# A quantised graph layer on one core: a fifth gathered row tile, TensorE transposes for all tiles, and lists of columns made at another place

## The chip, the cores and the metric

One Trainium2 chip, one core of it. The metric is the device time of the one launch in microseconds (us). The kernel before was run three times beside its profile: 136.32, 136.76 and 142.32 us, median 136.76.

## The reference, cut to what matters

N = 2048 nodes with D = 512 features; `adj` is 2048 x 2048 and sparse (the diagonal and about one in a thousand of the rest).

```python
h = relu(layernorm(x))
hq = round(min(h / act_alpha, 1) * 15)               # integers 0..15
wq = round(clip((w - mean(w)) / std(w) / wgt_alpha, -1, 1) * 7)   # integers -7..7
support = relu((hq @ wq) * act_delta * wgt_delta)    # 2048 x 512
sq = round(min(support / act_alpha2, 1) * 15)        # integers 0..15
x = x + (adj / s) @ sq * s * support_delta           # the large product
h = relu(layernorm(x))
x = x + L1_gnn(h, adj, ...)                          # attention over the places where adj is exactly 1
```

In the second layer everything is masked but the diagonal and the places where `adj == 1`; with no such place the attention is the identity and the layer adds `h`. The kernel counts such places in `adj`, and a general branch runs only when there are any; with these inputs it doesn't run.

## The kernel before

Everything goes by row tiles of 128 nodes, t = 0..15. It has one instruction stream for each engine (`sync`, `scalar`, `gpsimd`, `vector`, `tensor`), written out by hand, with semaphores between them; the order of the work is the order of the code.

**The first phase** (to about 61 us) makes the quantised support `sup` tile by tile. VectorE takes the statistics of x (`stats`, `normalise`), GpSimd makes from them the negative mean, the inverse root and their product (`centre`, `inverse_root`, L786: `nm`, `rs`, `nb`), ScalarE rounds to integers (`round_h`), the tile is transposed, VectorE bounds it to 0..15 (`bound_hT`, L1055), TensorE multiplies by the weights (`support`, L1361), ScalarE applies relu and scale (`relu_sup`) and VectorE writes the result twice, as f16 `sup_h` and as 32-bit `sup` (`quantise_sup`, L1059 and L1060). The transposes of tiles 0 to 5 are TensorE's (`transposes`, L1347); those of tiles 6 to 15 are DMA transposes on SP's queue (L462), `TURN = 6` being the border.

In the same phase the products of row tiles 0 to 3 are summed as `sup` arrives: `aggregate_first(j)` multiplies the j-th 128 columns of four row tiles by `sup` tile j. `adj` is held as a sum of two parts: `hi` is its f16 rounding (ScalarE, `split_piece`), `lo` the remainder (`lo_of_piece`), so each step has four f16 matmuls with `hi` (L1374) and four 32-bit ones with `lo` (L1379). The 20 `lo` pieces of the first five chunks are shared out by `POOL_LO`: GpSimd makes piece 0 and pieces 10 to 19 (L755), VectorE the rest (L1066). In GpSimd's stream the pieces from 10 stand behind the whole loop over the statistics. TensorE's iteration j has `support(j-1)`, half of `aggregate_first(j-2)`, the transposes of tile j (j < 6) and the other half.

**The second phase** runs row tiles 4 to 15 to their end, one after the other on TensorE. A *dense* tile takes 16 f16 and 16 32-bit matmuls (`aggregate`, L1435 and L1441) and a whole split by ScalarE (`split_hi`) and VectorE (`split_lo`, L1115). A *picked* tile (`SPARSE = (9, 11, 13, 15)`) takes only the columns in which it has anything: in the first phase VectorE reduces each half tile to the largest magnitude in each column (`flag_half`, L1072; eight halves), then `list_values` and two TensorE transposes (`list_members`, standing behind the 16 f16 matmuls of tile 4) give a list of node numbers for each tile, six rounds of `find` sort out up to 48 of them in each of 8 spans, `find_places` makes row numbers, and the lists go through DRAM to turn them (`turn_lists` on SP, L432 and L435). GpSimd then issues for each picked tile three indirect DMAs for the columns of `adj` (`gather_rows`, L824) and three for the rows of `sup` (`gather_sup`, L836), and behind each group one or more inverse roots (`second_root`, L743). ScalarE rounds and widens what arrived (`split_high`, `widen` L583), VectorE takes the remainder (`split_rest`, L1110), and TensorE needs eight matmuls (`aggregate_picked`, L1409 to L1418).

Behind each tile VectorE adds the product to x and takes statistics (`residual`, L1260), GpSimd the root, ScalarE the relu (`relu2`, L589), VectorE the result (`result`, L1122), SP the store. The last tile goes in two halves (`last_residual`, L1271; `last_result`).

## Time and profile before

| what | us |
|---|---|
| three runs: lowest, median, highest | 136.32, 136.76, 142.32 |
| the profiled execution, its own time | 135.41 |
| its span from first to last instruction | 133.6 |
| PE busy | 115.9 (87%) |
| VectorE (DVE) busy | 113.2 (85%) |
| ScalarE (ACT) busy | 96.2 (72%) |
| GpSimd (POOL) busy | 69.6 (52%) |

The span is 1.8 us shorter than the execution's own time. In the rows of a timeline the first column is the start of an instruction in us from the span's start, the second how long it took; a bracket at the end says how long the engine had been idle before it and what released it. On VectorE the next instruction can start some 0.08 us before the end of the one before.

### The profile page before, as it was taken

To read this page: it belongs to the slowest core of one execution; us is meant where nothing else is said; L and a number is where in the kernel's file an instruction comes from. 1 tells how busy PE (TensorE), PEld (TensorE's weight loads), DVE (VectorE), ACT (ScalarE), POOL (GpSimd) and SP (SyncE) were. 2 spreads that over 40 slices of the span, in tenths; PEclk is the share of its full clock that TensorE was granted. 3 is DMA by queue.
4 is the path that set the end of the run, shared out by engine and by line. 5 is a ranking of instruction groups with operands and counts; after the bars stand their busy time and mean duration, and the time that the engine had idled before them with its cause. 6 is when DMAs were issued, how large, how long until landed. Compare 5 with 4: busy or idle time off the path is not lost.

```text
span 133.6 us, 1932 instructions
## 1 busy us (share of the span) xinstructions
PE 115.9 (87%) x558; PEld 70.1 (52%) x558; DVE 113.2 (85%) x249; ACT 96.2 (72%) x145; POOL 69.6 (52%) x104
## 2 busy tenths in 40 slices
PE   0299999969997699999999999999999999999700
PEld 0296445535644165545666656574856757648500
DVE  0689989939987987994999999999949999999990
ACT  3668967677749979756999997989708789936200
POOL 2464534143860753994000078997897897880120
PEclk9999999999999999999999999999999999999965
DMA  4999999997599999999896489715815333426423
GB/s 124 358 422 341 421 416 391 355 231 203 117 302 344 173 241 315 346 385 417 258 373 244 36 348 417 285 39 180 270 45 193 104 121 117 135 79 235 159 73 99
DMA packets 18288, 32.45 MB, mean 243 GB/s; under 512 B 7841, under 2 KB 10658, under 8 KB 16738
## 3 DMA queue, kind: packets, MB, share of 16 engines
q1 hardware_dynamic: 15730, 24.29, 54.5%
q10 hardware_dynamic: 1584, 5.64, 13.1%
q0 software_dynamic: 960, 2.36, 6.2%
q8 instruction: 6, 0.10, 0.3%
q14 instruction: 8, 0.07, 0.3%
HBM read 24.66 MB, written 6.30 MB: 232 GB/s over the span
## 4 chain that ended last, share of the span: by engine, by line
POOL 25%; DVE 24%; issue 21%; PE 8%; ACT 8%; DMA 4%; DVEq 0%; ACTq 0%; POOLq 0%
POOL narrow L836 7%; DVE st L1015 6%; POOL lo L755 6%; POOL raw L824 5%; POOL rs L743 4%; PE acc L1361 4%; DVE ring L1122 4%; DVE x_sb L1260 4%; DMA h_iT<-h_i 3%; ACT z_sup L567 2%; ACT hi L525 2%; DVE lo L1115 2%; ACT junk L540 2%; PE acc L1374 2%; PE acc L1379 2%
## 5 line engine op out<-in xcount | busy, mean ns | idle before, releaser
L1441 PE MATMUL acc<-sup,lo 128*128 128x512 f32 x128 | 32.0, 402 | 0.0
L1435 PE MATMUL acc<-sup_h,hi 128*128 128x512 f16 x128 | 29.0, 380 | 0.0
L1441 PEld LDWEIGHTS acc<-sup,lo 128*128 128x128 f32 x128 | 24.0, 188 | 5.7
L540 ACT ACTIVATE junk<-raw,below 128x2048 uint8<-128x2048 f32 x12 | 23.9, 1993 | 0.4
L1379 PE MATMUL acc<-sup,lo 128*128 128x512 f32 x64 | 21.7, 450 | 0.3 <-DVE sup L1060 0.3
L824 POOL DMA_INDIRECT raw<-adj_g,at_sb x12 | 11.9, 993 | 18.3 <-DMA at_sb<-at_d 15.2
L1435 PEld LDWEIGHTS acc<-sup_h,hi 128*128 128x128 f16 x128 | 11.9, 98 | 15.4 <-issue 2.2
L1015 DVE BATCH_NORM_STATS2 st<-x_sb 128x6 f32<-128x512 f32 x29 | 19.4, 685 | 0.4
L1361 PE MATMUL acc<-w_q,h_qT 128*128 128x512 bf16 x64 | 16.4, 381 | 3.1 <-DVE h_qT L1055 3.0
L836 POOL DMA_INDIRECT narrow<-sup_d,at_sb x12 | 16.9, 1412 | 3.7 <-issue 3.7
L743 POOL TENSOR_TENSOR rs<-ve,minus_half 128x2 f32<-128x2 f32 (+2 forms) x16 | 14.3, 895 | 6.4 <-DVE ve L1025 6.1
L1374 PE MATMUL acc<-sup_h,hi 128*128 128x512 f16 x64 | 17.1, 380 | 0.5 <-DVE sup_h L1059 0.5
L1115 DVE TENSOR_TENSOR lo<-raw,hi 128x2048 fp32r<-128x2048 f32 x7 | 16.0, 2282 | 1.8 <-ACT hi L532 1.8
L532 ACT ACTIVATE hi<-raw 128x2048 f16<-128x2048 f32 x7 | 13.3, 1907 | 4.7 <-PE acc L1379 2.4
L755 POOL TENSOR_TENSOR lo<-raw,hi 128x512 fp32r<-128x512 f32 x11 | 13.3, 1221 | 5.9 <-ACT hi L525 5.9
L567 ACT ACTIVATE z_sup<-acc,cn 128x512 int16<-128x512 f32 x16 | 10.9, 681 | 7.2 <-PE acc L1361 7.2
L1379 PEld LDWEIGHTS acc<-sup,lo 128*128 128x128 f32 x64 | 12.0, 189 | 4.4 <-DVE sup L1060 0.9
L559 ACT ACTIVATE h_i<-x_sb,nb,rs 128x512 int16<-128x512 f32 x14 | 11.1, 807 | 2.8 <-POOL nb L786 2.6
L589 ACT ACTIVATE ring<-x_sb,mv 128x512 f32<-128x512 f32 x15 | 10.0, 711 | 3.7 <-DVE ve L1025 2.6
L525 ACT ACTIVATE hi<-raw 128x512 f16<-128x512 f32 x20 | 12.3, 618 | 0.0
L1122 DVE SCALAR_TENSOR_TENSOR ring<-ring,rs,x_sb 128x512 f32<-128x512 f32 x15 | 10.6, 749 | 2.0 <-POOL rs L743 2.0
L583 ACT ACTIVATE wide<-narrow 128x1536 fp32r<-128x1536 f16 x4 | 5.9, 1487 | 7.3 <-DMA narrow<-sup_d,at_sb 7.3
(117 smaller groups left out, 153.5 us busy)
## 6 DMA issues: line engine op xcount, KB each, us to landing
raw<-adj_t SPq DMA_DIRECT2D x11, 1024.0 KB, 5.5
raw<-adj_t ACTq DMA_DIRECT2D x8, 512.0 KB, 6.0
out<-ring SPq DMA_DIRECT2D x15, 256.0 KB
x_sb<-x SPq DMA_DIRECT2D x3, 1024.0 KB, 14.2
sup_d<-sup_h SPq DMA_DIRECT2D x4, 512.0 KB
w_sb<-weight SPq DMA_DIRECT2D x4, 258.0 KB, 4.0
raw<-adj_t ACTq DMA_DIRECT2D x1, 1024.0 KB, 5.6
x_sb<-x SPq DMA_DIRECT2D x1, 512.0 KB, 5.8
```

Of the source, the lines that this page charges most:

```text
L540: nc.scalar.activation(junk[:, :], raw[:, k % RAW, :], ACT.Relu, bias=below[:, :], accum_out=screen[:, k:k + 1]).then_inc(screened, 1)
L743: nc.gpsimd.tensor_tensor(rs[:, a:a + m], ve[:, a:a + m], minus_half[:, 0:m], ALU.pow).then_inc(r_ready, 1)
L755: nc.gpsimd.tensor_tensor(lo[:, k % PARTS, cols], raw[:, k % RAW, cols], hi[:, k % PARTS, cols], ALU.subtract).then_inc(lo_by_pool, 1)
L824: nc.gpsimd.indirect_dma_start(picked(n)[:, j * P:(j + 1) * P], None, adj_g, bass.IndirectOffsetOnAxis(ap=at_sb[:, 0, n * BLOCKS + j:n * B ...
L836: nc.gpsimd.indirect_dma_start(narrow[:, n, j * D:(j + 1) * D], None, sup_d, bass.IndirectOffsetOnAxis(ap=at_sb[:, 1, n * BLOCKS + j:n * B ...
L1015: return nc.vector.bn_stats(st[:, t, :], x_sb[:, t, :])
L1115: nc.vector.tensor_tensor(lo[:, k % PARTS, :], raw[:, k % RAW, :], hi[:, k % PARTS, :], ALU.subtract).then_inc(lo_ready, 1)
L1361: ins = nc.tensor.matmul(ps_S[j % 2][:, :], h_qT[:, j % 2, k * P:(k + 1) * P], w_q[:, k, :], start=(k == 0), stop=(k == KD - 1))
L1374: nc.tensor.matmul(acc[t][:, :], part(hi, k % PARTS, at), sup_h[:, j, :], start=(j == 0), stop=False)
L1379: ins = nc.tensor.matmul(acc[t][:, :], part(lo, k % PARTS, at), sup[:, j, :], start=False, stop=(j == T - 1))
L1435: nc.tensor.matmul(bank[:, cols], part(hi, k % PARTS, j), sup_h[:, j, cols], start=(j == 0), stop=False)
L1441: ins = nc.tensor.matmul(bank[:, cols], part(lo, k % PARTS, j), sup[:, j, cols], start=False, stop=(j == T - 1))
```

## The change

- `SPARSE` gets a fifth picked tile, 14, which was dense. The buffers for picked tiles stay at four sets (`TAKEN = 4`), so tile 15's gathers and its own columns (`load_own(4)`, on SP ahead of the store of tile 6) wait until tile 9 has been multiplied.
- All tiles are transposed by TensorE; the DMA transposes are gone, and with them `TURN`, `h_iT` and `h_turned`.
- The two reductions of the fifth tile make ten `flag_half`; they start one tile sooner. `lo` pieces 8 and 9 go from VectorE to GpSimd, piece 8 standing ahead of the statistics of tiles 14 and 15 in GpSimd's stream and piece 9 behind them.
- `list_members` stands behind five f16 matmuls of tile 4 in place of 16; `find` comes before `split_lo(5)`; the last `match_replace` comes behind `find_places`; the lists are turned on ScalarE's queue (`store_lists`, `load_lists`) around `split_hi(6)`.
- The late orders on ScalarE and VectorE and the groups of `second_roots` are written anew.

```diff
-SPARSE = (9, 11, 13, 15)
+SPARSE = (9, 11, 13, 14, 15)
...
-    POOL_LO = [0] + list(range(10, 4 * (GT + 1)))
+    WIDE, TAKEN = 2, 4
+    POOL_LO = [0] + list(range(8, 4 * (GT + 1)))
...
-        second_roots = [(0, GT), (4, 4), (8, 2), (10, 2)] + [(t, 1) for t in range(12, T)]
+        second_roots = [(0, GT), (4, 3), (7, 1), (8, 2), (10, 2)] + [(t, 1) for t in range(12, T)]
...
-            for j in range(TURN, T):
-                wait_h(sp, j)
...
-                sp.dma_start_transpose(h_iT[:, j % SLOTS, :, :], h_i[:, j % SLOTS, :]).then_inc(h_turned[j % SLOTS], 16)
...
             for t in range(T - 1):
+                if t == 6:
+                    load_own(4)
                 store(t)
...
+            def store_lists():
+
+                act.wait_ge(found_ready, 2)
+                act.dma_start(at_d.rearrange("y (q s) -> q y s", s=PICKED), found_at[0:S * LISTS, :, :]).then_inc(at_out, 16)
...
             screen_ones(2)
             screen_ones(3)
+            store_lists()
+            split_hi(6)
+            load_lists()
...
             for n in range(EARLY + 1, FIRST + 1):
                 a, m = first_ln[n - 1]
+                if a == 14:
+
+                    lo_of_piece(POOL_LO[1])
                 centre(n, a, m)
...
-            for p in POOL_LO[1:]:
+            for p in POOL_LO[2:]:
                 lo_of_piece(p)
...
+                if n >= TAKEN:
+                    wait_used(pool, n - TAKEN)
                 for j in range(BLOCKS):
                     nc.gpsimd.indirect_dma_start(
...
+            for n in range(S):
+                gather_rows(n)
+                gather_sup(n)
+                second_root(n)
...
             list_values()
-            split_lo(5)
             take_members()
             for r in range(PICKED // 8):
                 find(r)
-            find_places()
+            split_lo(5)
...
+            split_rest(4)
             result(10)
             result(11)
-            count_row()
+            residual(14)
             result(12)
+            last_residual(T - 1)
             result(13)
-            residual(14)
-            last_residual(T - 1)
             result(14)
             dve.wait_ge(last_var, 1)
...
-                    if t == GT:
-                        list_members()
+                        if t == GT and j == 4:
+                            list_members()
...
-                if j < TURN:
+                if j < T:
                     aggregate_first(j - 2, range(GT // 2))
                     transposes(j)
```

In GpSimd's stream of before, the statistics of tiles 12 and 13 (`nm`, `rs`, `nb`), those of tiles 14 and 15, and then the `lo` pieces from 10 (128x512 each):

```order
L728 TENSOR_SCALAR nm<-mv 128x2
L743 TENSOR_TENSOR rs<-ve,minus_half 128x2
L786 TENSOR_TENSOR nb<-nm,rs 128x2
L728 TENSOR_SCALAR nm<-mv 128x2
L743 TENSOR_TENSOR rs<-ve,minus_half 128x2
L786 TENSOR_TENSOR nb<-nm,rs 128x2
L755 TENSOR_TENSOR lo<-raw,hi 128x512 x10
```

The same place in the stream of the changed kernel:

```order
L726 TENSOR_SCALAR nm<-mv 128x2
L741 TENSOR_TENSOR rs<-ve,minus_half 128x2
L787 TENSOR_TENSOR nb<-nm,rs 128x2
L726 TENSOR_SCALAR nm<-mv 128x2
L741 TENSOR_TENSOR rs<-ve,minus_half 128x2
L787 TENSOR_TENSOR nb<-nm,rs 128x2
L753 TENSOR_TENSOR lo<-raw,hi 128x512
L726 TENSOR_SCALAR nm<-mv 128x2
L741 TENSOR_TENSOR rs<-ve,minus_half 128x2
L787 TENSOR_TENSOR nb<-nm,rs 128x2
L753 TENSOR_TENSOR lo<-raw,hi 128x512 x11
```

One `lo` (piece 8) has come between the two groups of statistics, and eleven in place of ten stand behind the second group, piece 9 the first of them.

GpSimd's stream of before at the gathers: each group is three gathers of `adj_g` into `raw`, three of `sup_d` into `narrow`, then inverse roots.

```order
L824 DMA raw<-adj_g,at_sb 128x128 x3
L836 DMA narrow<-sup_d,at_sb 128x512 x3
L743 TENSOR_TENSOR rs<-ve,minus_half 128x2
L824 DMA raw<-adj_g,at_sb 128x128 x3
L836 DMA narrow<-sup_d,at_sb 128x512 x3
L743 TENSOR_TENSOR rs<-ve,minus_half 128x2
L743 TENSOR_TENSOR rs<-ve,minus_half 128x1 x3
L862 TENSOR_TENSOR rs<-mv,minus_half 128x1
```

The changed kernel, from the group of tile 13 on:

```order
L829 DMA raw<-adj_g,at_sb 128x128 x3
L841 DMA narrow<-sup_d,at_sb 128x512 x3
L741 TENSOR_TENSOR rs<-ve,minus_half 128x1
L829 DMA raw<-adj_g,at_sb 128x128 x3
L841 DMA narrow<-sup_d,at_sb 128x512 x3
L741 TENSOR_TENSOR rs<-ve,minus_half 128x2
L829 DMA raw<-adj_g,at_sb 128x128 x3
L841 DMA narrow<-sup_d,at_sb 128x512 x3
L741 TENSOR_TENSOR rs<-ve,minus_half 128x2
L741 TENSOR_TENSOR rs<-ve,minus_half 128x1 x3
L860 TENSOR_TENSOR rs<-mv,minus_half 128x1
```

A group of six gathers has been added, and the roots of tiles 10 and 11, 12, 13 and 14 (the row of 128x2 and the three of 128x1 behind the last group) stand behind it.

VectorE in before from the last reductions (`most`) to the first maximum of `find`:

```order
L1059 TENSOR_SCALAR sup_h<-z_sup 128x512
L1060 TENSOR_SCALAR sup<-z_sup 128x512
L1072 TENSOR_REDUCE most<-raw 128x8
L1080 SCALAR_TENSOR_TENSOR value<-most,node 128x64
L1083 TENSOR_REDUCE beyond<-most 128x1
L1115 TENSOR_TENSOR lo<-raw,hi 128x2048
L1088 CAST members<-acc 32x256
L1094 MAX found<-members 32x8
```

In the changed kernel:

```order
L1052 TENSOR_SCALAR sup_h<-z_sup 128x512
L1053 TENSOR_SCALAR sup<-z_sup 128x512
L1065 TENSOR_REDUCE most<-raw 128x8 x2
L1073 SCALAR_TENSOR_TENSOR value<-most,node 128x80
L1076 TENSOR_REDUCE beyond<-most 128x1
L1081 CAST members<-acc 40x256
L1096 MAX found<-members 40x8
```

Two reductions stand behind the last `sup` in place of one, and the `lo` of 128x2048 (tile 5's dense split) no longer stands ahead of the cast that takes the lists from PSUM.

## Rows read from the trace of the kernel before

**Rows 1.** The page, chain of work that ended last, by engine.

```profile
POOL 25%; DVE 24%; issue 21%; PE 8%; ACT 8%; DMA 4%; DVEq 0%; ACTq 0%; POOLq 0%
```

**Rows 2.** Timeline of POOL, 60 to 134 us: gathers and roots.

```profile
77.15 1.24 POOL L824 DMA_INDIRECT raw<-adj_g,at_sb  x1 [15.25 <-DMA at_sb<-at_d]
...
82.47 2.61 POOL L836 DMA_INDIRECT narrow<-sup_d,at_sb  x1 [0.30 <-issue]
...
108.03 1.07 POOL L743 TENSOR_TENSOR rs<-ve,minus_half 128x2 f32<-128x2 f32 x1
109.30 1.02 POOL L824 DMA_INDIRECT raw<-adj_g,at_sb  x1 [0.20 <-issue]
110.62 0.95 POOL L824 DMA_INDIRECT raw<-adj_g,at_sb  x1 [0.30 <-issue]
...
116.73 0.96 POOL L836 DMA_INDIRECT narrow<-sup_d,at_sb  x1 [0.30 <-issue]
```

**Rows 3.** Timeline of ACT: widening of tile 15's gathered rows.

```profile
119.48 1.49 ACT L583 ACTIVATE wide<-narrow 128x1536 fp32r<-128x1536 f16 x1 [2.18 <-DMA narrow<-sup_d,at_sb]
```

**Rows 4.** Timeline of PE: first phase, first dense tile, last tiles.

```profile
22.47 1.04 PE L1361 MATMUL acc<-w_q,h_qT 128*128 128x512 bf16 x4
...
23.59 0.80 PE L1379 MATMUL acc<-sup,lo 128*128 128x512 f32 x2
...
25.37 1.04 PE L1361 MATMUL acc<-w_q,h_qT 128*128 128x512 bf16 x4
...
55.92 1.04 PE L1361 MATMUL acc<-w_q,h_qT 128*128 128x512 bf16 x4
...
61.04 3.63 PE L1435 MATMUL acc<-sup_h,hi 128*128 128x512 f16 x16
...
114.92 0.39 PE L1409 MATMUL acc<-sup_h,high 128*128 128x512 f16 x1
...
116.73 3.63 PE L1435 MATMUL acc<-sup_h,hi 128*128 128x512 f16 x16
...
123.86 0.28 PE L1409 MATMUL acc<-sup_h,high 128*128 128x256 f16 x1
```

**Rows 5.** Timeline of DVE, 22 to 62 us.

```profile
24.67 0.43 DVE L1055 TENSOR_SCALAR h_qT<-acc 128x512 bf16<-128x512 int16 x1
...
25.21 0.42 DVE L1060 TENSOR_SCALAR sup<-z_sup 128x512 fp32r<-128x512 int16 x1
...
40.69 0.29 DVE L1055 TENSOR_SCALAR h_qT<-h_iT 128x512 bf16<-128x512 int16 x1 [1.24 <-DMA h_iT<-h_i]
...
41.59 0.68 DVE L1066 TENSOR_TENSOR lo<-raw,hi 128x512 fp32r<-128x512 f32 x1
...
43.20 0.23 DVE L1030 TENSOR_SCALAR ve<-mv,cn 128x2 f32<-128x2 f32 x1
...
55.94 1.38 DVE L1060 TENSOR_SCALAR sup<-z_sup 128x512 fp32r<-128x512 int16 x1
...
59.86 1.21 DVE L1072 TENSOR_REDUCE most<-raw 128x8 f32<-128x1024 f32 x1
```

**Rows 6.** Timeline of POOL: first `lo` piece behind the statistics.

```profile
44.76 1.15 POOL L755 TENSOR_TENSOR lo<-raw,hi 128x512 fp32r<-128x512 f32 x1
```

**Rows 7.** Timeline of DVE, 62 to 134 us: lists, a split, the end.

```profile
65.53 0.41 DVE L1088 CAST members<-acc 32x256 f32<-32x256 bf16 x1
...
71.73 0.23 DVE L1101 TENSOR_SCALAR found_at<-found,base 32x48 int32<-32x48 f32 x1
...
81.98 2.28 DVE L1115 TENSOR_TENSOR lo<-raw,hi 128x2048 fp32r<-128x2048 f32 x1
...
122.68 1.44 DVE L1122 SCALAR_TENSOR_TENSOR ring<-ring,rs,x_sb 128x512 f32<-128x512 f32 x2
124.06 0.75 DVE L1260 SCALAR_TENSOR_TENSOR x_sb<-acc,cn,x_sb 128x512 f32<-128x512 f32 x1
...
125.86 0.47 DVE L1271 SCALAR_TENSOR_TENSOR x_sb<-acc,cn,x_sb 128x256 f32<-128x256 f32 x1
```

## What I predict, and why

> **What bounds the kernel now.** I read the page's chain of work that ended last first, then the timelines of the four engines in the order in which that chain runs through them. By busy time TensorE looks like the bound. The chain says otherwise: GpSimd has the largest share of it, a quarter of the span [rows 1]. GpSimd does nothing from 62 us until the lists are back from DRAM at 77.15 and then issues gathers, one after the other, until 116.73 + 0.96 = 117.69 [rows 2]. The reader is to see three things there. A gather takes 0.95 us and 0.30 pass before it, so 1.27 each; a root with its gap takes 109.30 - 108.03 = 1.27; and some gathers take much longer, as the 2.61 us of the one at 82.47. That one was issued while VectorE ran a 2.28 us subtraction from 81.98 to 84.26, and it ended 0.8 us behind it [rows 2, 7]. Four groups and three roots so take 117.69 - 77.15 = 40.54 us, in which five such subtractions lie, one for each of the dense tiles 7, 8, 10, 12 and 14, the one shown being the first.
>
> Two paths meet at tile 15. TensorE reaches it at 123.86 [rows 4]. Its gathered rows are widened from 119.48 to 120.97 [rows 3], 3.3 us behind the last gather's end, so they are early by about 3 us. A change that takes time from TensorE but adds time to GpSimd has those 3 us and what it gains ahead of 77.15; beyond that the end is GpSimd's.
>
> **TensorE's part.** A dense tile costs 123.86 - 116.73 = 7.13 us, a picked one 116.73 - 114.92 = 1.81 [rows 4]. Tile 14 so takes 5.3 us off TensorE. An iteration of the first phase with its four transposes takes 25.37 - 22.47 = 2.90 us [rows 4]; ten more of them put `support(15)` at 25.37 + 10 x 2.90 = 54.4, if nothing waits, against 55.92 now. The DMA transposes cost more in waits than TensorE's cost in work, so this alone gains 1.5 us (from 0 to 1.5, as VectorE is nearly as full: reading a transposed tile from PSUM takes 0.43 us, 24.67, against 0.29 from SBUF, 40.69 [rows 5]).
>
> **The `lo` pieces 8 and 9.** Here I expect the new waits. TensorE needs piece j in the second part of `aggregate_first(j)`, two iterations behind the transposes of tile j. In the iteration that begins at 22.47 the 32-bit part begins at 23.59, 1.1 us in, and the transposed tile is read at 24.67, 2.2 us in [rows 4, 5]. So piece 9 is wanted 2.90 + 1.1 - 2.2 = 1.8 us behind the read of transposed tile 10, and piece 8 is wanted 2 x 2.90 + 1.1 - 2.2 = 4.7 us behind the read of tile 8.
>
> Piece 9 stands on GpSimd behind the statistics of tiles 14 and 15, and VectorE makes their variance in the same turn as it reads tile 10. Now that takes from 40.69 to 43.20 + 0.23, 2.74 us; less the `lo` piece it no longer makes (0.68 at 41.59, 0.6 from start to start), plus 0.14 for PSUM: 2.3 us [rows 5]. From there to the end of GpSimd's next `lo` piece it is 44.76 + 1.15 - 43.43 = 2.5 us now [rows 5, 6]. Piece 9 is ready 4.8 us behind the read and TensorE waits 2.9 us. Piece 8 stands behind the statistics of tiles 12 and 13: the same 2.74 + 0.14 (VectorE still makes a `lo` piece in that turn), plus one reduction that now stands between (1.21 at 59.86, 1.1 from start to start), plus 2.5: 6.5 us, wanted at 4.7, so a wait of 1.8. Both together 4.7 us, with 54.4 gives 59.1 for `support(15)`: 3.2 us later than now. The ends are 0 (both pieces hidden) and 7 (both waits half as long again); behind them wait the rest of TensorE's phase and with it every later reduction.
>
> **The lists.** The last reduction begins at 59.86 now [rows 5]; later by 3.2 us and with one more reduction ahead, it ends at 59.86 + 3.2 + 1.1 + 1.2 = 65.4. The list's transposes no longer wait for 16 matmuls, nor the cast for a whole split: I put the cast at 66.0, 0.6 us behind (an estimate, three short operations; from 0.4 to 1.5). From the cast to the first row numbers it is 71.73 - 65.53 = 6.2 us now, less the last replacing, half of a round of 1.0: 5.7. From there to the first gather it is 77.15 - 71.73 = 5.4 [rows 2, 7], and I see nothing that shortens it: ScalarE's queue has the same two transfers, and `split_hi(6)`, 1.9 us, fits into the first one's flight. First gather at 66.0 + 5.7 + 5.4 = 77.1. The 4.5 us that the new order of the lists gains are eaten by the first phase and the two reductions: no change at 77.15.
>
> A cost that I leave to the range: VectorE's writes of `sup` take 0.42 us alone (25.21) but 1.38 at 55.94 [rows 5], while GpSimd makes `lo` pieces. With GpSimd making two more, up to two such waits of 1 us can come on or go off the way to the last reduction.
>
> **The gathers.** A fifth group adds 6 x 1.27 = 7.6 us and a root 1.3; one subtraction of VectorE (tile 14's) goes, and with it a stretch of 2.61 - 0.95 = 1.6. The last gather ends at 77.1 + 40.5 + 7.6 + 1.3 - 1.6 = 125.0 against 117.69: 7.3 us later. The ends are 4 (two more of the holds gone) and 9.5. The wait for tile 9's buffer costs nothing: that tile is multiplied by 100, the fifth group begins near 117.
>
> Here a rule of the Trainium skill speaks for a shorter sum. "SBUF — State Buffer", section "Who interferes with whom", tells that a VectorE `tensor_tensor` did not stall a DMA issued from GpSimd in a probe, and infers that making descriptors needs only the write side of the port that the two engines share; the same section says that a VectorE instruction with two SBUF inputs does contend with a GpSimd instruction that reads SBUF. By the probe the four holds left would go; by 82.47 they stay, since the gather was held. I go by the row.
>
> **The tail.** VectorE's last orders now depend on GpSimd twice. The roots of tiles 10 and 11 stand behind the fifth group: 125.0 + 1.1 = 126.1. `result(10)` and `result(11)` follow, 1.44 us as at 122.68: 127.5; `residual(14)`, which takes 125.86 - 124.06 = 1.8 now: 129.3; `result(12)`: 130.0. `last_residual`, at 125.86 now [rows 7], begins then. By the other branch, 125.0 + 3.3 puts the widened rows at 128.3 and TensorE's first half near 128.8, so VectorE's queue ends last, 4.1 us later than now. Between the last statistics and the last result stands one more `result`, 0.7 us. The sum is 4.8 us.
>
> TensorE reaches tile 15 at 123.86 + 3.2 - 5.3 = 121.8 plus half a microsecond for the list: its saving is real and hidden, because the rows come at about 126.8.
>
> The profiled execution took 135.41 us, the median of the runs is 136.76, 1.0% more. 135.41 + 4.8 = 140.2, times 136.76 / 135.41, makes **141.6 us**.
>
> **The rivals.**
>
> *Pieces 8 and 9 in time.* If GpSimd gets the variances earlier than I count, the first phase gains 1.5 us, the lists are back 4.7 us earlier, at 72.4, and the last gather ends at 120.3. The end is then where it is now: 4.8 - 4.7 = 0.1, so 136.9. For it speaks that GpSimd is idle for long stretches there; against it that it is idle because it waits for VectorE's variance, whose place in VectorE's stream doesn't move ahead. The rule above ends in the same place by another way. Without four holds of 1.6 us the last gather ends near 118.6, the widened rows come at 121.9, and TensorE with tile 15 at 122.3 sets an end that is 0.5 to 1 us earlier than now with the extra `result` counted: 136.
>
> *Faster: TensorE sets the end.* Its place is GpSimd's first gather, and its price the 5.3 us of tile 14 with the 1.5 of the transposes. TensorE would reach tile 15 at 123.86 - 6.8 = 117.1 and the end would come 6.1 us earlier: 130.5. It decides at the last gather's end: 3.8 us before tile 15 is wanted, so at 113.3, with a first gather at 65.4. Half of it, still over 2%, needs a first gather near 69.5. For it speaks that TensorE is full from 61 us on; against it that even the lists' own chain of 5.7 + 5.4 us behind a reduction that can't end before 60 leaves 71 as the earliest start.
>
> *Slower still.* The waits at `lo` pieces come out longer, two writes of `sup` more are held, and a gather more: 4.8 + 3 = 7.8, so 144.6. Another road leads there: TensorE stands idle before tile 15, and it is seen in no row here what clock it has after such a gap.
>
> **How the numbers follow.** Forecast 0.55, slower still 0.20, pieces in time (with the rule's way) 0.20, faster 0.05. About 2% (2.7 us) is what a measurement of this kernel can tell from no change, so the first two are slower by more than that, 0.75; 0.20 within it; 0.05 faster. The range that leaves out 2 in 10 goes from 138.0, between the pieces in time and the forecast's lower end, to 145.5, just above the slower case; the forecast alone has 139.5 to 143.6.
>
> **What would show it.** In the profile of the changed kernel: TensorE waits for GpSimd's `lo` in `aggregate_first(8)` and `aggregate_first(9)`, 1.8 and 2.9 us; tile 4 begins near 64; the first gather stands at 77, not before 75; thirty gathers end near 125; TensorE waits several us for tile 15's rows; VectorE's results of tiles 10 and 11 wait for GpSimd's root. It is wrong if the first gather stands before 73, if gathers are closer than 1.27 us, or if TensorE has no gap ahead of tile 15.

## The result and the profile after

| | before | after |
|---|---|---|
| median of runs on the same chip, us | 137.16 (136.2 to 142.32, 10 runs) | 144.78 (141.37 to 146.59, 10 runs) |
| profiled execution, its span | 135.41, 133.6 | 142.88, 141.1 |
| TensorE busy | 115.9 (87%) | 115.6 (82%) |
| GpSimd busy | 69.6 (52%) | 76.5 (54%) |

The ratio is 1.0396, interval 1.0328 to 1.0464: the change is slower. All ratios here are of the fast runs alone (those within 1.5% of their kernel's fastest; 5 of the changed kernel's 12 executions), so this one lies below the ratio of the medians above, 1.056. The forecast was 141.6 us, and 140.2 for the profiled execution, which took 142.88.

First the chain of work that ended last, by engine, in the kernel after, to be held against [rows 1].

```profile
POOL 30%; PE 24%; issue 17%; DVE 15%; DMA 2%; ACT 2%; DVEq 0%; POOLq 0%
```

GpSimd's share has grown from 25 to 30%, and TensorE's from 8 to 24%, since the chain now runs through TensorE in most of the first phase. TensorE's timeline there (answers to [rows 4]):

```profile
38.11 1.04 PE L1354 MATMUL acc<-w_q,h_qT 128*128 128x512 bf16 x4 [0.46 <-DVE h_qT L1048]
...
40.41 0.70 PE L1372 MATMUL acc<-sup,lo 128*128 128x512 f32 x2 [0.83 <-POOL lo L753]
...
46.06 0.70 PE L1372 MATMUL acc<-sup,lo 128*128 128x512 f32 x2 [2.51 <-POOL lo L753]
...
59.37 1.04 PE L1354 MATMUL acc<-w_q,h_qT 128*128 128x512 bf16 x4
...
64.42 1.25 PE L1428 MATMUL acc<-sup_h,hi 128*128 128x512 f16 x5
```

The two new waits for GpSimd's `lo` are there, 0.83 us for piece 8 and 2.51 for piece 9; `support(15)` is at 59.37 and tile 4 at 64.42, 3.4 us behind [rows 4]. VectorE's last reductions, the cast and the first row numbers follow (answers to [rows 5, 7]):

```profile
63.24 2.33 DVE L1065 TENSOR_REDUCE most<-raw 128x8 f32<-128x1024 f32 x2
...
66.30 0.42 DVE L1081 CAST members<-acc 40x256 f32<-40x256 bf16 x1 [0.23 <-PE acc L1383]
...
72.04 0.24 DVE L1088 TENSOR_SCALAR found_at<-found,base 40x48 int32<-40x48 f32 x1
```

In spite of 3.4 us more of first phase, the row numbers are only 0.3 us later than in [rows 7]: the new order of the lists has made up the rest. What comes now it does not. The first fence is ScalarE's queue in the kernel after, the second SP's in the same kernel, the third SP's in the kernel before, the fourth busy times by stage in the kernel after: the stretch and its length, the busy us and the instructions of PE, PEld (TensorE's weight loads), DVE, ACT and POOL, then the granted clock, the busy share of the DMA engines and GB/s.

```profile
72.47 0.55 ACTq L569 DMA_DIRECT2D at_d<-found_at  x1
...
76.35 1.16 ACTq L575 DMA_DIRECT2D at_sb<-at_d  x2
```

```profile
68.74 13.55 SPq L413 DMA_DIRECT2D raw<-adj_t  x4
```

```profile
72.15 0.34 SPq L432 DMA_DIRECT2D at_d<-found_at  x1
74.28 0.93 SPq L435 DMA_DIRECT2D at_sb<-at_d  x2
```

```profile
72.00:74.00 2.00, 2.00 (x11) 0.81 (x10) 1.93 (x7) 0.87 (x1) 0.00 (x0) 1.00 1.03 430
74.00:76.00 2.00, 2.00 (x11) 1.10 (x10) 2.00 (x2) 1.13 (x2) 0.00 (x0) 1.00 0.72 282
```

The store of the lists is issued at 72.47 and the loads that bring them back at 76.35, 3.9 us later; before it was 2.1. Between them the DMA engines are loaded (a busy share of 1.03 and then 0.72, where the kernel before had 0.15 in both stretches) with the 1 MB loads of dense tiles that SP issued from 68.74 on. In the kernel before SP itself carried the lists and came to the next loads only at 75.38.

GpSimd's gathers, the first, those that took over 1.3 us and the last, and the roots behind them (answers to [rows 2]):

```profile
79.44 1.24 POOL L829 DMA_INDIRECT raw<-adj_g,at_sb  x1 [14.19 <-DMA at_sb<-at_d]
...
86.00 2.12 POOL L841 DMA_INDIRECT narrow<-sup_d,at_sb  x1 [0.30 <-issue]
...
90.70 2.31 POOL L829 DMA_INDIRECT raw<-adj_g,at_sb  x1 [0.30 <-issue]
...
99.16 2.97 POOL L829 DMA_INDIRECT raw<-adj_g,at_sb  x1 [0.19 <-issue]
...
107.48 2.30 POOL L841 DMA_INDIRECT narrow<-sup_d,at_sb  x1 [0.30 <-issue]
...
113.12 1.38 POOL L829 DMA_INDIRECT raw<-adj_g,at_sb  x1 [0.30 <-issue]
...
125.52 0.95 POOL L841 DMA_INDIRECT narrow<-sup_d,at_sb  x1 [0.30 <-issue]
126.48 2.00 POOL L741 TENSOR_TENSOR rs<-ve,minus_half 128x2 f32<-128x2 f32 x3
```

From the first gather's start to the last one's end it is 47.03 us, where 40.54 were needed for four groups. Five gathers are held. Four of them were issued under one of the four subtractions of a dense tile that VectorE still makes in this stretch; the short one, at 113.12, was issued under `split_rest`, a subtraction of 0.68 us that began at 113.00. Two of the dense ones:

```profile
85.02 2.28 DVE L1111 TENSOR_TENSOR lo<-raw,hi 128x2048 fp32r<-128x2048 f32 x1
...
89.89 2.29 DVE L1111 TENSOR_TENSOR lo<-raw,hi 128x2048 fp32r<-128x2048 f32 x1 [0.79 <-issue]
```

86.00 + 2.12 = 88.12 is 0.82 us behind the end of the subtraction (85.02 + 2.28), 90.70 + 2.31 = 93.01 is 0.83 behind the other's (89.89 + 2.29).

The end, on TensorE, on VectorE, and by stage:

```profile
121.63 0.88 PE L1411 MATMUL acc<-wide,rest 128*128 128x512 f32 x3
125.18 0.28 PE L1402 MATMUL acc<-sup_h,high 128*128 128x256 f16 x1 [2.67 <-ACT high L557]
128.22 0.82 PE L1405 MATMUL acc<-narrow,high 128*128 128x256 f16 x3 [2.76 <-DMA narrow<-sup_d,at_sb]
...
129.74 1.01 PE L1411 MATMUL acc<-wide,rest 128*128 128x256 f32 x3 [0.48 <-ACT wide L564]
...
131.85 0.84 PE L1411 MATMUL acc<-wide,rest 128*128 128x256 f32 x3
```

```profile
127.32 1.42 DVE L1118 SCALAR_TENSOR_TENSOR ring<-ring,rs,x_sb 128x512 f32<-128x512 f32 x2 [0.89 <-POOL rs L741]
128.65 0.75 DVE L1251 SCALAR_TENSOR_TENSOR x_sb<-acc,cn,x_sb 128x512 f32<-128x512 f32 x1
...
131.13 0.48 DVE L1262 SCALAR_TENSOR_TENSOR x_sb<-acc,cn,x_sb 128x256 f32<-128x256 f32 x1
...
132.73 0.48 DVE L1262 SCALAR_TENSOR_TENSOR x_sb<-acc,cn,x_sb 128x256 f32<-128x256 f32 x1 [0.41 <-PE acc L1411]
...
135.71 0.88 DVE L1129 SCALAR_TENSOR_TENSOR ring<-ring,rs,x_sb 128x256 f32<-128x256 f32 x2
```

```profile
120.00:126.00 6.00, 2.79 (x12) 1.19 (x10) 5.66 (x18) 2.73 (x3) 4.48 (x6) 1.00 0.46 146
126.00:128.00 2.00, 0.00 (x0) 0.00 (x0) 1.11 (x3) 0.00 (x0) 1.98 (x4) 0.82 0.37 119
128.00:134.00 6.00, 3.99 (x17) 3.09 (x17) 5.35 (x15) 3.32 (x4) 1.48 (x3) 0.50 0.37 134
```

TensorE is done with tile 14 at 122.5 and then stands for the rows of tile 15: 2.67 us, 2.76 and 0.48. From 128 on its granted clock is 0.50, the lower of the two levels. VectorE's results of tiles 10 and 11 wait for the root behind the fifth group, `last_residual` begins at 131.13 (125.86 in [rows 7]), and its second half waits 0.41 us for TensorE. VectorE ends at 136.59, and the span 4.5 us behind it, 3.45 before.

### The profile page after: what moved, and what is told of

It is laid out like the page before. It is cut to its first block, busy times and chain, and to the rows that moved or that the text cites. A ratio compares the mean times of both kernels' runs of the same rounds, so it can differ in the third digit from the quotient of the medians.

```text
span 141.1 us, 1990 instructions
## 1 busy us (share of the span) xinstructions
PE 115.6 (82%) x574; PEld 68.9 (49%) x574; DVE 114.0 (81%) x249; ACT 93.9 (67%) x143; POOL 76.5 (54%) x116
## 4 chain that ended last, share of the span: by engine, by line
POOL 30%; PE 24%; issue 17%; DVE 15%; DMA 2%; ACT 2%; DVEq 0%; POOLq 0%
POOL raw L829 13%; POOL narrow L841 11%; PE acc L1354 8%; PE acc L1372 7%; PE acc L1367 5%; POOL rs L741 3%; DVE most L1065 3%; DVE sup L1053 3%; PE acc L1340 2%; DVE st L1013 2%; DMA narrow<-sup_d,at_sb 2%; POOL lo L753 2%; DVE h_qT L1048 1%; PE acc L1411 1%; ACT wide L564 1%
## 5 line engine op out<-in xcount | busy, mean ns | idle before, releaser
L829 POOL DMA_INDIRECT raw<-adj_g,at_sb x15 | 18.5, 1235 | 18.0 <-DMA at_sb<-at_d 14.2
L1428 PE MATMUL acc<-sup_h,hi 128*128 128x512 f16 x112 | 25.6, 380 | 0.0
L523 ACT ACTIVATE junk<-raw,below 128x2048 uint8<-128x2048 f32 x11 | 21.9, 1994 | 2.8 <-issue 2.5
L1434 PEld LDWEIGHTS acc<-sup,lo 128*128 128x128 f32 x112 | 21.0, 188 | 5.0
L753 POOL TENSOR_TENSOR lo<-raw,hi 128x512 fp32r<-128x512 f32 x13 | 15.3, 1195 | 8.4 <-ACT hi L508 8.3
L1367 PE MATMUL acc<-sup_h,hi 128*128 128x512 f16 x64 | 18.7, 379 | 0.3 <-DVE sup_h L1052 0.3
L1372 PEld LDWEIGHTS acc<-sup,lo 128*128 128x128 f32 x64 | 11.7, 189 | 9.6 <-issue 5.1
L515 ACT ACTIVATE hi<-raw 128x2048 f16<-128x2048 f32 x6 | 11.4, 1900 | 4.6 <-PE acc L1372 2.3
L741 POOL TENSOR_TENSOR rs<-ve,minus_half 128x2 f32<-128x2 f32 (+3 forms) x17 | 13.1, 774 | 2.4 <-DVE ve L1023 2.1
L1111 DVE TENSOR_TENSOR lo<-raw,hi 128x2048 fp32r<-128x2048 f32 x6 | 13.6, 2282 | 0.8 <-issue 0.8
L1048 DVE TENSOR_SCALAR h_qT<-acc 128x512 bf16<-128x512 int16 x15 | 6.4, 423 | 7.8 <-PE acc L1340 7.7
L1065 DVE TENSOR_REDUCE most<-raw 128x8 f32<-128x1024 f32 x10 | 12.0, 1209 | 0.0
```

The lines of the kernel that those rows point to most:

```text
L523: nc.scalar.activation(junk[:, :], raw[:, k % RAW, :], ACT.Relu, bias=below[:, :], accum_out=screen[:, k:k + 1]).then_inc(screened, 1)
L741: nc.gpsimd.tensor_tensor(rs[:, a:a + m], ve[:, a:a + m], minus_half[:, 0:m], ALU.pow).then_inc(r_ready, 1)
L753: nc.gpsimd.tensor_tensor(lo[:, k % PARTS, cols], raw[:, k % RAW, cols], hi[:, k % PARTS, cols], ALU.subtract).then_inc(lo_by_pool, 1)
L829: nc.gpsimd.indirect_dma_start(picked(n)[:, j * P:(j + 1) * P], None, adj_g, bass.IndirectOffsetOnAxis(ap=at_sb[:, 0, n * BLOCKS + j:n * B ...
L1065: nc.vector.tensor_reduce(most[:, n // 2, n % 2 * T // 2:(n % 2 + 1) * T // 2], half_place(n).rearrange("p (k i) -> p k i", i=P), AX_X, AL ...
L1367: nc.tensor.matmul(acc[t][:, :], part(hi, k % PARTS, at), sup_h[:, j, :], start=(j == 0), stop=False)
```

## The experiments

Each kernel is the changed one but for its edit, unless it says "the kernel before". Ratios are to the kernel before, on the same chip, with the interval; its median there was 136.89 to 137.27. Most experiments have four runs (e8 six, e12 twelve) and intervals that are 1 to 3.5% wide, so smaller differences between their ratios are not told apart. Of the profiled executions:

| us | first dense tile on TensorE | first row numbers | first gather | last gather's end | span | median | ratio |
|---|---|---|---|---|---|---|---|
| before | 61.04 | 71.73 | 77.15 | 117.69 | 133.6 | 137.16 | |
| after | 64.42 | 72.04 | 79.44 | 126.47 | 141.1 | 144.78 | 1.040 |
| e1 four tiles | 67.17 | 74.36 | 82.12 | 123.08 | 143.7 | 143.90 | 1.042 |
| e2 fifth tile alone | 62.91 | 74.68 | 80.33 | 127.86 | 141.7 | 143.43 | 1.045 |
| e3 `lo` back | 62.88 | 70.52 | 78.83 | 125.80 | 139.3 | 141.98 | 1.040 |
| e4 lists first | 66.30 | 74.25 | 78.98 | 127.77 | 142.1 | 143.12 | 1.042 |
| e8 e3 and e4 | 62.77 | 70.41 | 75.40 | 123.68 | 137.2 | 141.02 | 1.035 |
| e9 quarters | 64.67 | 72.31 | 80.07 | 123.30 | 143.2 | 144.93 | 1.063 |
| e12 e8 and e9 | 62.77 | 70.41 | 75.58 | 119.40 | 135.7 | 137.19 | 1.009 |

### One part of the change alone

**e1**: tile 14 dense again, the rest of the change kept.

```diff
-SPARSE = (9, 11, 13, 14, 15)
+SPARSE = (9, 11, 13, 15)
...
+            split_lo(ordinal(14))
```

> The changed kernel with tile 14 dense again (four picked tiles, eight reductions), all else as changed. Theory G (GpSimd's chain of gathers sets the end, and the fifth group is what makes it late): the last gather ends near 119 to 120 us in place of 126.5, the rows of tile 15 are early again, TensorE with a dense tile 14 sets the end, 3 to 4 us behind the kernel before: ratio 1.02 to 1.03, so 2 to 3 us less than the change. Rival F (the first phase alone is what costs, and the fifth group is hidden): 1.04 to 1.06, since 5.3 us of TensorE come back on a path that TensorE sets.

Ratio 1.0419 [1.0246, 1.0591]: in F's range, but with G's upper end inside the interval, so it is not shown to be nearer to the kernel before than the whole change. The profiled execution was the longest of the four (145.46, the shortest 141.69). Without the fifth group the gathers end at 123.08, and TensorE reaches tile 15 at 129.91 with no gap: the end is TensorE's, 6.1 us later than in [rows 4]. Of that 3.4 are the first phase as in the changed kernel, some 1.6 a fall of the clock behind the wait for piece 9 (last section), and 1.1 had come up before that wait. VectorE's late orders, which are the changed kernel's, end another 7 us behind TensorE, where it was 4.2 before. So F holds only in part: the first phase is 3.4 of the 10.1 us by which this span is longer.

**e2**: the fifth tile alone, in the kernel before; VectorE still makes pieces 8 and 9, the DMA transposes and SP's carrying of the lists stay.

```diff
-SPARSE = (9, 11, 13, 15)
+SPARSE = (9, 11, 13, 14, 15)
...
+            second_root(3)
+            gather_rows(4)
+            gather_sup(4)
```

> The kernel before with the fifth gathered tile alone (four sets of buffers, ten reductions; DMA transposes, the places of the lo pieces and of the lists as before; the roots of tiles 10 and 11 ahead of the fifth group). Theory G: the first gather at 78 to 79 us (two reductions more), the last one ends 7 to 9 us later than before at 125 to 127, TensorE has a gap ahead of tile 15, ratio 1.03 to 1.05 although TensorE's first phase is that of before. Rival F: 0.97 to 1.00, as TensorE loses 5.3 us and nothing in the first phase is later.

1.045 [1.0309, 1.0592], as G has it. With two reductions more ahead of the lists the row numbers come 3.0 us later than before, the gathers end at 127.86 and TensorE waits for tile 15. So the fifth tile alone costs about as much as the whole change, and the whole change without it (e1) is not shown to cost less: the costs lie on two paths side by side, and taking one away leaves the other. In e2 row numbers come to the first gather in 5.65 us, as in the kernel before (5.4): SP carries the lists there ahead of its loads.

### The way to the first gather

**e3**: `lo` pieces 8 and 9 back on VectorE.

```diff
-    POOL_LO = [0] + list(range(8, 4 * (GT + 1)))
+    POOL_LO = [0] + list(range(10, 4 * (GT + 1)))
...
+            lo_of_piece(8)
             flag_half(1)
```

> The changed kernel with lo pieces 8 and 9 back on VectorE. Theory G: TensorE's waits for GpSimd's lo in aggregate_first (0.8 and 2.5 us) go, tile 4 begins 2.5 to 3.5 us earlier (61 to 62), the first gather and the end as much earlier: ratio 1.015 to 1.03. Rival: the waits are given back by the reductions or the lists, whose place is set elsewhere; the first gather stays within 1 us of 79.4 and the ratio at 1.035 to 1.045.

The waits for GpSimd's `lo` are gone, but tile 4 comes 1.5 us earlier, not 3.3. VectorE has 1.4 us more to do, and two of its writes of `sup` are long:

```profile
44.87 1.20 DVE L1049 TENSOR_SCALAR sup_h<-z_sup 128x512 f16<-128x512 int16 x1
45.98 1.37 DVE L1050 TENSOR_SCALAR sup<-z_sup 128x512 fp32r<-128x512 int16 x1
```

GpSimd makes `lo` pieces from 44.76 to 47.07 beside them; alone the second takes 0.42 us [rows 5], and the first took 0.28 in the changed kernel at 61.74. TensorE waits 0.89 us (put down to ScalarE) and 0.69 us (put down to the second of these) there. This is the cost that the prediction left to its range. Ratio 1.0402 [1.0287, 1.0518]; the profiled execution is 1.65 us shorter, the median 2.8, but the first gather comes only 0.6 earlier: row numbers to gather now takes 8.3 us. What the first phase gave back was lost on the lists' way.

**e4**: SP's loads of the last dense tiles wait for the lists.

```diff
+            sp.wait_ge(at_in, 32)
             load_adj(GT + 3)
             load_adj(GT + 4)
```

> The changed kernel with SP's loads of the dense tiles 7 and 8 held until the lists are back. Two transfers of the lists took 3.9 and 3.1 us where they took 2.1 and 2.9 before. If the two loads of 1 MB issued just ahead made the first one slow: row numbers to first gather 5.4 us as before in place of 7.4, first gather near 77.4, end 1.5 to 2 us earlier, ratio 1.025 to 1.03. If it is ScalarE's queue: 7.4 us stay, ratio 1.035 to 1.045.

ScalarE's queue, then GpSimd:

```profile
74.68 0.55 ACTq L570 DMA_DIRECT2D at_d<-found_at  x1
...
76.08 0.97 ACTq L576 DMA_DIRECT2D at_sb<-at_d  x2
```

```profile
78.98 2.02 POOL L830 DMA_INDIRECT raw<-adj_g,at_sb  x1 [11.85 <-DMA at_sb<-at_d]
```

From the issue of the store to that of the loads 1.4 us instead of 3.9, from the row numbers to the gather 4.7 instead of 7.4. So the loads in flight were the cause. The ratio hardly shows it (1.0423 [1.0293, 1.0553]; the median is 1.7 us lower). In this execution, the longest of its kernel, the row numbers were 2.2 us later, 1.6 of it by the clock.

**e8**: both edits.

> The changed kernel with pieces 8 and 9 of lo back on VectorE and the loads of the last dense tiles held on SP until the lists are back. Theory F (the two costs ahead of the first gather add: the list is ready 1.6 us earlier by the first, and its round trip 2.3 us shorter by the second): first gather near 75.7 instead of 79.4, last gather's end near 122.5, time near 139.5 in the profiled run, ratio 1.015 to 1.025. Rival G (the first gather waits for something else, or the end doesn't follow it): first gather at 78 to 79, ratio 1.035 to 1.04.

First gather at 75.40, 4.0 us earlier, last one's end 123.68, 2.8 earlier; 1.0349 [1.0277, 1.0422]. The first gather and the profiled execution's 139.11 are about what F gave, the last gather's end is 1.2 us later than that; the median, 3.8 us below the changed kernel's, leaves the ratio at the edge of G's.

### The held gathers

**e5** and, in the kernel before, **e6**: the subtraction in another form of instruction.

```diff
-                nc.vector.tensor_tensor(lo[:, k % PARTS, :], raw[:, k % RAW, :], hi[:, k % PARTS, :],
-                                        ALU.subtract).then_inc(lo_ready, 1)
+                nc.vector.scalar_tensor_tensor(lo[:, k % PARTS, :], raw[:, k % RAW, :], 1.0, hi[:, k % PARTS, :],
+                                               ALU.mult, ALU.subtract).then_inc(lo_ready, 1)
```

> The changed kernel with VectorE's subtraction for dense tiles (raw - hi, 128x2048, two SBUF inputs) written as scalar_tensor_tensor (raw * 1.0 - hi) in place of tensor_tensor. In the changed kernel five gathers issued under those subtractions took 1.4 to 3.0 us instead of 0.95. Theory F (the form of the instruction holds GpSimd): the held gathers go, the last gather ends about 5 us earlier after the first, the first-to-last stretch falls from 47.0 to about 42 us, ratio to before about 1.01. Rival G (any two-input VectorE instruction of 2 us holds GpSimd while it is being issued): five gathers stay at 2 to 3 us, the stretch stays at 47, ratio 1.04. The subtraction itself by the row of 128x512 (0.75 against 0.68 us) would take some 2.35 us instead of 2.28.

> The kernel before with the same rewriting of the subtraction. Theory F: its five held gathers go, its last gather ends 4 to 6 us earlier, but TensorE reaches tile 15 only 0 to 1 us earlier, so the time falls by 0 to 1% (ratio 0.99 to 1.00). Rival G: no change, ratio 1.00, five gathers still held.

The other form holds them just as long: in e5 five gathers of 2.32, 2.02, 2.97, 2.30 and 1.37 us, the subtraction itself 2.28 as before (not the 2.35 that I gave it); in e6 four of 2.78, 2.44, 2.27 and 1.90, and a root of 2.80. Ratios 1.051 [1.0427, 1.0593] and 0.9892 [0.9834, 0.9949]. The second interval leaves out 1, but nothing in that profile differs (span 133.3 against 133.6); I don't count it as a gain.

**e9**: each subtraction in four pieces of 128x512.

```diff
+                for q in range(4):
+                    c = slice(q * PIECE, (q + 1) * PIECE)
+                    ins = nc.vector.tensor_tensor(lo[:, k % PARTS, c], raw[:, k % RAW, c], hi[:, k % PARTS, c], ALU.subtract)
+                ins.then_inc(lo_ready, 1)
```

> The changed kernel with each of VectorE's subtractions of a dense tile (128x2048) written as four of 128x512. Theory F (a gather starts only when VectorE's running two-input subtraction has ended, and then takes 0.83 us: 86.00 + 2.12 is 0.82 behind the end of the subtraction that began at 85.02, 90.70 + 2.31 is 0.83 behind): no gather takes over 1.6 us, the five held gathers' 5.9 us of excess fall to under 2, the stretch from first to last gather falls from 47.0 to 43 or 44, time 3 us less than the changed kernel's, ratio 1.015 to 1.025. VectorE pays 4 x 0.68 = 2.7 us for 2.28. Rival G (the hold has another cause, or the pieces hold one gather after another): stretch 46 to 47, ratio 1.035 to 1.045.

GpSimd in this kernel, the longest of its gathers and the last:

```profile
120.63 1.40 POOL L841 DMA_INDIRECT narrow<-sup_d,at_sb  x1 [0.30 <-issue]
122.34 0.96 POOL L841 DMA_INDIRECT narrow<-sup_d,at_sb  x1 [0.30 <-issue]
```

No gather takes over 1.40 us, and the stretch is 43.2 us instead of 47.0: the part of theory F on the gathers holds. Its part on the time falls: 1.0633 [1.0495, 1.0771]. One row of VectorE says where the 3.2 us went in the profiled execution:

```profile
115.77 0.75 DVE L1253 SCALAR_TENSOR_TENSOR x_sb<-acc,cn,x_sb 128x512 f32<-128x512 f32 x1 [4.17 <-remote]
```

It stood 4.17 us before `residual(10)`, whose matmuls had ended at 110.1, put down to no engine of this core. `split_high(3)`, TensorE's tile 13 and `split_high(4)` came late behind it, and TensorE's clock fell to the lower level at 124 to 126 (0.50). The other three runs were as long (143.89 to 146.64). I don't know what this stand was.

**e12**: e8 with the quarters.

> Pieces 8 and 9 of lo on VectorE, the lists ahead of the last dense loads, and the subtractions in four pieces; the roots and TensorE's gaps as in the changed kernel. First gather at 75.5, no gather over 1.6 us, last one's end near 119.5, 7 us earlier than in the changed kernel. Theory F (the end follows the last gather until TensorE is reached): TensorE comes to tile 15 at 120.6 and its rows at 123, end of the span near 134, ratio 0.99 to 1.01. Rival G (in the kernel with the pieces alone VectorE stood 4.2 us before residual(10), with nothing in the program that it still had to wait for, and TensorE stood in tile 13: that belongs to the pieces and comes again): last gather near 119.5 all the same, a wait of VectorE of over 2 us between 105 and 115, ratio 1.02 to 1.03.

The page's chain, then GpSimd, then TensorE:

```profile
PE 59%; DVE 27%; issue 3%; ACT 1%; DVEq 0%
```

```profile
75.58 1.99 POOL L827 DMA_INDIRECT raw<-adj_g,at_sb  x1 [11.97 <-DMA at_sb<-at_d]
...
118.45 0.95 POOL L839 DMA_INDIRECT narrow<-sup_d,at_sb  x1 [0.30 <-issue]
```

```profile
120.00 0.85 PE L1413 MATMUL acc<-wide,rest 128*128 128x512 f32 x3
121.22 0.28 PE L1404 MATMUL acc<-sup_h,high 128*128 128x256 f16 x1 [0.37 <-ACT high L558]
...
122.99 0.39 PE L1410 MATMUL acc<-sup,rest 128*128 128x256 f32 x1 [1.16 <-DVE rest L1104]
```

137.19 us against 136.97, ratio 1.0085 [1.0041, 1.0129], and no stand of VectorE as in e9. The last gather ends 7.1 us earlier than in the changed kernel; TensorE reaches tile 15 at 121.22 and waits 0.37 us, GpSimd is out of the chain, and the median is 7.6 us lower. So the three edits together take back nearly the whole loss. Two of them undo costs of the change, at the `lo` pieces and at the lists. The third doesn't: the kernel before has held gathers too (82.47 in [rows 2]), and cutting the subtraction shortens the gathers by about half of what the fifth group adds to them (4.5 us from e8 to this kernel; the group and its root took 8.2 us in the changed kernel, from 118.28 to 126.47). The quarters in the kernel before were not tried. e12 doesn't beat the kernel before: TensorE is done 1.2 us sooner than there ([rows 4]: tile 15 at 123.86, some 2.1 us of work), but VectorE ends 6.8 us behind TensorE, 4.2 before, with the results of tiles 10 and 11 and `residual(14)` in its way; that these are the cause was not tried alone.

### The end

**e7**: TensorE kept busy in the gaps before and in tile 15 with 12, 14 and 3 matmuls into an unused bank.

```diff
+                if t == T - 1:
+                    pe.wait_ge(x1_ready, 13)
+                    keep_warm(12)
```

> The changed kernel with 29 matmuls into an unused bank while TensorE waits for tile 15's rows, so that it isn't idle there. Nothing else is changed. Theory F (the half clock after the gap costs): the granted clock stays at 1.00 until the end, tile 15's second half takes 1.1 instead of 1.6 to 1.9 us, the time falls by 0.5 to 1.0 us, ratio 1.03. Rival G (VectorE's queue of late results ends last, whatever TensorE's clock): clock 1.00, time within 0.3 us, ratio 1.04.

The granted clock stays at 1.00 to 134 us and the second half of tile 15 takes 1.06 us, where it was 1.9. The time does not fall: the median is within 0.3 us of the changed kernel's, as G has it, though the ratio, 1.0595 [1.0495, 1.0695], is above G's 1.04. Counted from the last gather's end, the span's end comes 14.2 us later, 14.6 in the changed kernel, 0.4 sooner. VectorE is busy without a gap from 128.47 until 132.28, when its turn comes to `last_residual`, and some of the idle matmuls stood in the way: the rows had landed by 129.2, when ScalarE began to widen them, and were multiplied from 130.26.

**e10**: e8, with the root and results of tiles 10 and 11 ahead of the fifth group, and TensorE kept busy (12, 8 and 2 matmuls). **e11**: the same with the quarters.

```diff
+                if n < S - 1:
+                    second_root(n)
+                if n == S - 2:
+                    second_root(n + 1)
```

> Pieces 8 and 9 on VectorE and the lists ahead of the loads, as in the run before with both, and at the end two more edits: the root of tiles 10 and 11 ahead of the fifth group, with their results ahead of residual(13), and 12, 8 and 2 matmuls into an unused bank in TensorE's gaps before and in tile 15. In the run with the first two edits VectorE reached the second half of tile 15 at 130.01 and TensorE finished it then too, at half clock: either alone can't help, both together can. Theory F: granted clock 1.00 to the end, VectorE's last residual begins when TensorE's first half is ready, end 1 to 1.5 us earlier than there, ratio 1.02 to 1.03. Rival G (the stores set the end, or TensorE's matmuls into the unused bank delay it): no change, ratio 1.035.

> All of it together: pieces 8 and 9 on VectorE, lists ahead of the loads, subtractions in four pieces, the root of tiles 10 and 11 ahead of the fifth group, TensorE kept busy in its gaps. Theory F (the end follows the last gather): first gather at 75.5, last one's end near 120, end of span 132.5 to 134, ratio 0.99 to 1.00: level with the kernel before, since TensorE's saved tile then just pays for the fifth group. Rival G (the pieces don't free the gathers): ratio 1.02 to 1.03.

Both theories F fell: 1.0512 [1.0376, 1.0648] and 1.0238 [1.0108, 1.0368], no better than the same kernels without these edits (1.035 and 1.009); the medians are 1.8 and 2.2 us longer, but the intervals overlap. One row of GpSimd in e11 and one of VectorE in e10:

```profile
116.82 1.15 POOL L742 TENSOR_TENSOR rs<-ve,minus_half 128x2 f32<-128x2 f32 x1 [4.72 <-DVE ve L1024]
```

```profile
131.12 0.75 DVE L1119 SCALAR_TENSOR_TENSOR ring<-ring,rs,x_sb 128x512 f32<-128x512 f32 x1 [2.53 <-ACT ring L583]
```

In e11 the root stood 4.72 us for VectorE's variance, with the whole fifth group behind it (its first gather at 118.14, 111.64 in e12); e11's ratio is G's figure, but not for G's reason, as no gather but the first took over 1.43 us. This execution was e11's longest (142.12, median 139.41), so the others need not have stood as long. VectorE's variance was late behind two stands like that of e9, 1.85 us at 103.52 and 0.92 at 112.45, again put down to no engine of this core. In e10 `result(12)` waited 2.53 us for ScalarE, whose `relu2(12)` stands behind the widening, and 8 matmuls were too few: a wait of 2.03 us stayed and the last half again took 1.87. As far as this one execution shows, a root that frees VectorE must not stand where it can hold gathers.

## Why the prediction came out as it did

The direction and both paths were right; the size was 2.7 us short in the profiled execution and 3.2 in the median (as a ratio 1.035 was forecast, and 1.040 came by the runs compared, 1.056 by the medians). Step by step:

- **TensorE's first phase.** `support(15)` was put at 59.1 and came at 59.37, from terms that missed in opposite ways, so that the agreement is luck: the waits were 0.83 and 2.51 us instead of 1.8 and 2.9, and the transposes on TensorE didn't bring 1.5 us. Less the waits the phase would be at 56.0, where it was at 55.92. e3 fits, as tile 4 there is still 1.8 us later than before, with the long writes of `sup` in it. The term was given as 0 to 1.5 and should have been taken at 0.
- **The lists to the first row numbers.** Last reduction 65.4 put, 65.57 measured; cast 66.0 and 66.30; row numbers 71.7 and 72.04.
- **Row numbers to the first gather**: this is the step that failed. It was put at 5.4 us with "ScalarE's queue has the same two transfers"; it took 7.4. I counted what stood on the queue that the lists were moved to, not what was freed on the queue that they left: SP's loads stood behind the lists before, and run beside them now. e4 settles it.
- **The gathers.** From the first to the last 47.9 us put, 47.03 measured; four long holds, as counted, a short one under `split_rest` that I didn't count, and no root as long as the 2.81 us that one of [rows 2]'s stretch took. The Trainium skill, "SBUF — State Buffer", section "Who interferes with whom", tells of a probe in which `tensor_tensor` did not stall a DMA issued from GpSimd; the forecast went by the row against it, and five held gathers, of 1.38 to 2.97 us, agree with the row. The other sentence of that section of the Trainium skill, that a VectorE instruction with two SBUF inputs contends with a GpSimd instruction that reads SBUF, fits e5 and e9: both forms of the subtraction held them (up to 2.97 us in e5 too), and shorter ones held them for less (at most 1.40 in e9). The rival that ended at 136 by the probe is out.
- **The tail.** From the last gather's end to the span's end the forecast has 13.4 us (138.4 less 125.0), and it took 14.6. TensorE reached its gap where it was put. Mis-sized were the waits for TensorE's second half at the lower clock (0.41 us on VectorE) and the time from VectorE's end to the span's end (1.05 us more). Two stores of 256 KB and the two of 128 KB of the last tile are issued from 134.57 to 136.95, where the kernel before has one of 256 KB and the same two; whether they cause it wasn't tried.
- **The rivals.** "Pieces in time" fell: with the pieces moved away (e3) tile 4 gains 1.5 us and the first gather 0.6, not 4.7. "TensorE sets the end" needs a last gather near 113; the earliest reached was 119.40. (For half of that gain the first gather would have to stand near 68.5, not 69.5: 65.4 and half of 6.1.) The median lies at the figure of "slower still", 144.6, by another road than its longer waits: the lists, and in some executions the clock. The road that it named, the clock behind the gap before tile 15, was there (0.50 from 128 us on), but e7, without it, is no faster.

What stays open is VectorE's stand in e9, behind which the gain of the quarters alone does not show in the time; and VectorE's late orders, on which e12 still loses 2.6 us, were not tried by themselves.

## What to carry to other kernels

When a transfer moves to another queue, look at what it held back on the old one: 1 MB loads that now ran beside a 15 KB store cost the lists over 2 us. A saving on one engine is worth what the next path leaves of it: here two paths were late by about the same, taking the fifth tile away (e1) or leaving the first phase alone (e2) did not bring the time back, and of the kernels tried only the one with three edits together (e12) did, to within 1%. Where gathers are issued beside VectorE, a subtraction of 2.3 us cut into four frees 4 us of the gathers' stretch, which is worth something only if VectorE's and ScalarE's orders behind it still fit.

## What the runs showed of the hardware that was not expected

Behind TensorE's wait of 2.5 us for piece 9 the granted clock fell in three of the six profiles of kernels that have this wait (e1, e4, e5) and in none of the eight that don't. The stages and TensorE's rows of e5:

```profile
46.00:49.00 3.00, 2.52 (x10) 1.56 (x10) 1.29 (x4) 0.00 (x0) 2.57 (x3) 0.67 0.91 322
49.00:52.00 3.00, 2.75 (x13) 1.39 (x14) 1.18 (x2) 1.13 (x2) 0.00 (x0) 0.76 1.03 376
```

```profile
46.48 0.74 PE L1372 MATMUL acc<-sup,lo 128*128 128x512 f32 x2 [2.52 <-POOL lo L753]
47.02 0.65 PE L1340 MATMUL acc<-ident,h_i 128*128 128x128 bf16 x4
...
51.57 0.40 PE L1340 MATMUL acc<-ident,h_i 128*128 128x128 bf16 x4
```

The iteration behind the wait took 51.57 - 47.02 = 4.55 us where the changed kernel's took 2.90 (46.61 to 49.51): 1.6 us lost on a wait of 2.5 that was otherwise the same. The changed kernel's own profile shows 1.00 throughout the first phase, so its account above holds without it. Its runs hint at more: the four executions whose mean granted clock was 0.951 to 0.953, the profiled one among them, took 141.37 to 142.88 us, the eight with 0.931 to 0.939 took 143.35 to 146.59. Where in those eight the clock fell is not on record, and how much of the spread it makes was not measured.
